# Decoder layer on one core: fills, loads, gelus and row stores in another order

## Chip, cores, metric

One core of one Trainium2 chip runs the whole program. The metric is device microseconds of one execution. Engines are named as in the profile: PE (TensorE), DVE (VectorE), ACT (ScalarE), POOL (GpSimd), SP (SyncE, which here issues most of the DMAs).

## What is computed

A decoder layer over 32 sequences of 128 tokens of width 128, with 16 heads of 8: causal self-attention, cross-attention over 120 context rows, then a mixture of 8 experts of which each token uses 2.

```
x = layernorm(x + attn(x, x, x, causal), g1, b1)
x = layernorm(x + attn(x, ctx, ctx), g2, b2)
p = softmax(x @ router_w + router_b); best two experts, weights softmax(top two p)
x = layernorm(x + sum_k w_k * (gelu(x @ w1[e_k] + b1[e_k]) @ w2[e_k] + b2[e_k]), g3, b3)
```

## The kernel before

Two blocks of code follow one another, with all engines meeting between them: `attention` and `mixture`.

**Attention** works on 64 units, one sequence in one of the two attentions each, in software-pipelined slots n from -11 to 66. Each engine has its own written-out list per slot, cut in four quarters u = 0..3. Four sequences are a group. For a group, PE turns and projects the source (`turn_source`, `project_keys`, `project_queries`), ACT, DVE and POOL in turn split the result into three bf16 parts (`keys_first`, `keys_rest` L1006, `keys_second`, `keys_third`; the same for queries, L1011), SP stores the parts to DRAM (`store_keys`, `store_queries`) and reads them back spread over partitions (`pack`, tiles `k_pack` and `q_pack`, a ring of five). Each unit has its natural scores (`scores`, L649 adds the mask by a matmul, L658) and row maxima on DVE (L947) four slots (LEAD) ahead of its slot; in its slot it gets the turned scores (L665), exponentials on ACT (L832), the causal selection on POOL (L1125), and later values (L687), turning back and output rows (L694 to L703), residual and statistics on DVE (L987 to L1000). Groups end in a layer norm: deviation on POOL (L1150 to L1155), scaling on ACT (L855), gain and bias on POOL (L1172, L1177). Slots -4 to -1 have natural scores only.

`k_pack` needs ones in spare partitions: DVE fills them, six memsets before slot -11 and four at slot -6 (L936). POOL sets up constants and the frames of `v_ext` (L1099). SP issues the weight loads in three lists: first, early, late (18 loads behind slot -11's place, waited for at slot 0 by ACT, PE and POOL).

**Routers.** The tokens are routed in four parts (`Router`): `first` (12 tiles of 128 tokens) and `second` (8 tiles) inside attention, `third` (8) and `fourth` (4) inside mixture. A router turns x2, takes logits on PE, shifts them on DVE (`shift_logits`), exponentials on ACT (`exp_logits`), picks the two best on DVE (`choose_best`, `choose_second`), counts on PE (`counts`), works out places on DVE (`places`, L264 to L279), weights (`exp_gap` on ACT, `weigh` L285 to L287 on DVE), and stores each tile's rows twice to `rows_dram`, sorted by expert, by indirect DMAs from POOL (`scatter`, L304). The second router's places stand at quarter (60, 0), ahead of `add_residual` at (60, 1); its eight pairs of stores stand at (60, 1) to (63, 3).

**Mixture** runs 39 blocks of 256 rows: rows in (`load_first`, `load_late`, L1381, L1389), turn (L1443), up (L1453), gelu on ACT (L1522), down (L1463), bias and share on DVE (`finish`, L1589 to L1598), indirect store on POOL (L1691, L1698). PE's body for block j turns block j+2, does up of j+1 and down of j. Blocks 0 to 11 use rows of the first two routers. Blocks 12 to 38 wait, on SP, for the late table, for the pads (`padded`: nine stores) and for the fourth router's stores:

```
            sp.wait_ge(table_done, 1)
            sp.wait_ge(padded, 16 * (E_ + 1))
            fourth.await_(sp, "scattered", 16 * TOPK * GB)
            late_turns(sp, load_late)
```

Pads are rows of zeros behind each expert's rows: one store of 910 KB (L1400) behind block 4's load, and eight of 130 KB (L1394), two behind each load of blocks 8 to 11, the first of which waits for `last_count` (L1606), which DVE gives behind `finish` of block 3, when `fourth` has its counts. DVE zeroes the pad tile (L1637) ahead of `third.choose_best`. `closing` is the layer norm of the last cross group, finished inside mixture. In the end SP reads all results back in eight groups, and PE, DVE, ACT and POOL add and normalise them.

## Time and profile before

| | |
|---|---|
| three runs | 670.54, 676.65, 672.2 us, median 672.2 us |
| the profiled execution | 676.79 us, its span 675.0 us |
| PE busy | 550.7 us (82%) |
| DVE busy | 377.1 us (56%) |
| ACT busy | 369.2 us (55%) |
| POOL busy | 373.4 us (55%) |
| mean granted TensorE clock | 0.872 |

[...] Busy time is a mean over stages with different limits. In the rows below a time in brackets is what the engine sat idle before the instruction, with what released it; SPq is the SP queue's issue of a DMA.

### The profile page before, as it was taken

The page shows a single profiled execution, that of the slowest core. Times are in us where ns is not written, and L with a number is a line of the kernel's source. Part 1 is how long each engine was busy: PE and PEld are TensorE (multiplying, and loading weights), DVE is VectorE, ACT ScalarE, POOL GpSimd, SP SyncE. Part 2 cuts the span into 40 slices and gives each one's busy share as a digit, 9 for nine tenths or more (in the row PEclk, how much of TensorE's full clock was granted, in tenths as well). Part 3 has the DMA queues.
Part 4 walks back from the last instruction along what each step waited for, and adds up shares of the span by engine and source line. Part 5 has one row for each costly group of instructions (what it writes and reads, how often), then busy time and mean ns, then how long its engine had stood idle before and what let it go on. Part 6 is the DMA issues. An engine that isn't in the chain of part 4 may idle for free. (4 is left out here: it accounts for less than half of the span.)

```text
span 675.0 us, 17748 instructions
## 1 busy us (share of the span) xinstructions
PE 550.7 (82%) x6028; PEld 401.5 (59%) x6067; DVE 377.1 (56%) x1106; ACT 369.2 (55%) x823; POOL 373.4 (55%) x521
## 2 busy tenths in 40 slices
PE   3698998788888987888888778747888999999490
PEld 1245554555655555556565456536788999999230
DVE  7745666566766675765775547525552434343182
ACT  2216676676776686676666557424844444444052
POOL 4206766765448356464338752663377377755274
PEclk9557999899998998999667876767889999999795
DMA  4964564766777688758544420106445555553542
GB/s 124 268 151 107 160 140 120 162 162 156 137 183 169 124 183 233 150 124 165 94 117 122 134 72 3 38 29 163 106 131 163 140 162 155 158 149 102 177 143 73
DMA packets 128165, 91.95 MB, mean 136 GB/s; under 512 B 26360, under 2 KB 117752, under 8 KB 128088
## 3 DMA queue, kind: packets, MB, share of 16 engines
q1 hardware_dynamic: 123544, 81.56, 50.7%
q0 software_dynamic: 4544, 9.38, 4.1%
q8 instruction: 46, 0.75, 0.5%
q14 instruction: 31, 0.25, 0.1%
HBM read 52.14 MB, written 38.24 MB: 134 GB/s over the span
## 5 line engine op out<-in xcount | busy, mean ns | idle before, releaser
L947 DVE TENSOR_REDUCE row_max<-bank 128x4 f32<-128x512 f32 (+1 forms) x256 | 166.8, 669 | 137.5 <-PE bank L658 132.1
L832 ACT ACTIVATE probs<-bank 128x512 f32<-128x512 f32 (+1 forms) x256 | 148.8, 594 | 64.4 <-PE bank L665 60.2
L658 PE MATMUL bank<-k_pack,q_pack 48*128 48x128 bf16 (+1 forms) x1024 | 107.2, 234 | 25.8 <-issue 8.1
L1125 POOL TENSOR_SCALAR_AFFINE_SELECT probs<-probs 128x512 f32<-128x512 f32 x128 | 80.3, 635 | 71.1 <-ACT probs L832 70.6
L658 PEld LDWEIGHTS bank<-k_pack,q_pack 48*128 48x128 bf16 x1024 | 63.8, 101 | 87.0 <-issue 72.5
L665 PE MATMUL bank<-q_pack,k_pack 50*128 50x128 bf16 (+1 forms) x1024 | 107.8, 237 | 0.4 <-ACT probs L832 0.4
L1522 ACT ACTIVATE hidden<-bank,b_all 128x256 f32<-128x256 f32 x156 | 64.8, 472 | 64.0 <-PE bank L1453 63.1
L1463 PE MATMUL bank<-w_all,hidden 128*128 x624 | 79.0, 282 | 7.9 <-ACT hidden L1522 7.1
L1463 PEld LDWEIGHTS bank<-w_all,hidden 128*128 128x128 f32 x624 | 78.1, 198 | 10.6 <-issue 8.8
L1453 PE MATMUL bank<-x_t,w 128*128 128x256 f32 x312 | 75.9, 387 | 0.0
L1698 POOL DMA_INDIRECT result_dram<-result,where x54 | 51.7, 958 | 35.1 <-DVE result L1598 23.8
L665 PEld LDWEIGHTS bank<-q_pack,k_pack 50*128 50x128 bf16 (+1 forms) x1024 | 69.7, 122 | 2.3 <-issue 0.8
L1453 PEld LDWEIGHTS bank<-x_t,w 128*128 128x128 f32 x312 | 57.8, 196 | 6.6
L1589 DVE TENSOR_TENSOR plain<-bank,b_all 128x256 f32<-128x256 f32 x39 | 16.6, 425 | 69.1 <-PE bank L1463 66.2
L687 PE MATMUL bank<-probs,v_ext_cross 120*32 120x128 f32 x1024 | 41.8, 314 | 7.5 <-DVE summed_cross L987 5.0
L649 PE MATMUL bank<-mask,ident_b 128*128 128x512 bf16 x90 | 38.8, 431 | 4.8 <-DMA q_pack<-q_dram 4.7
L687 PE MATMUL bank<-probs,v_ext_self 128*32 128x128 f32 x1024 | 36.2, 284 | 3.9 <-DVE summed_self L987 1.5
L687 PEld LDWEIGHTS bank<-probs,v_ext_cross 120*32 120x32 f32 x1024 | 31.4, 125 | 13.3 <-issue 5.6
L1140 POOL TENSOR_TENSOR k_parts<-k_res,k_parts 128x512 bf16<-128x512 f32 (+1 forms) x16 | 18.0, 1127 | 38.0 <-ACT k_parts L806 38.0
L844 ACT ACTIVATE values<-bank 128x256 f32<-128x256 f32 x64 | 24.5, 383 | 26.2 <-PE bank L687 26.2
L694 PE MATMUL bank<-ident,values 128*128 128x128 f32 x128 | 31.2, 329 | 9.1 <-ACT values L844 8.9
L1133 POOL CAST max_parts<-row_max 128x32 bf16<-128x32 f32 x32 | 6.8, 211 | 47.9 <-DVE row_max L947 47.9
(333 smaller groups left out, 991.0 us busy)
## 6 DMA issues: line engine op xcount, KB each, us to landing
q_pack<-q_dram SPq DMA_DIRECT2D x64, 192.0 KB, 4.8
w<-in_L_xattn_e_w SPq DMA_DIRECT2D x39, 256.0 KB
q_dram<-q_parts SPq DMA_DIRECT2D x16, 384.0 KB, 3.2
k_pack<-k_dram SPq DMA_DIRECT2D x32, 192.0 KB, 4.2
k_pack<-k_dram SPq DMA_DIRECT2D x32, 180.0 KB, 3.9
q_dram<-q_parts SPq DMA_DIRECT2D x16, 256.0 KB, 3.7
f_y<-result_dram SPq DMA_DIRECT2D x16, 256.0 KB, 6.1
x_rows<-rows_dram SPq DMA_DIRECT2D x27, 130.0 KB
```

Of the source, the lines that this page charges most:

```text
L649: nc.tensor.matmul(bank[:], ident_b[:], mask[:].rearrange("p h k -> p (h k)"), start=True, stop=False)
L658: mm = nc.tensor.matmul(bank[:, i * keys_n:(i + 1) * keys_n], q_pack[r0:r0 + ROWS, r_n, a, j_n * SQ:(j_n + 1) * SQ], k_pack[r0:r0 + ROWS, ...
L665: mm = nc.tensor.matmul(t_bank[u % 2][0:keys, i * SQ:(i + 1) * SQ], k_pack[r0:r0 + ROWS + SHIFT, r, a, j * keys:(j + 1) * keys], q_pack[r0 ...
L687: mm = nc.tensor.matmul(o_bank[k % 2][32 * j:32 * j + 32, SQ * side:SQ * (side + 1)], flat[:, at:at + 32], probs[0:keys, k % 2, PROB_SLOT[ ...
L694: mm = nc.tensor.transpose(o_bank[k % 2][:, 256 + 128 * side:384 + 128 * side], values[:, k % 2, side], ident[:])
L832: nc.scalar.activation(probs[0:keys, n % 2, 4 * u:4 * u + 4].rearrange("p h q -> p (h q)"), t_bank[u % 2][0:keys, :], ACT.Exp, scale=SCORE ...
L947: v.tensor_reduce(row_max[:, h % 2, j, NAT_SIDE[u], 4 * (u // 2):4 * (u // 2) + 4], n_bank[u % 2][:, 0:4 * keys].rearrange("p (h k) -> p h ...
L1125: gp.affine_select(out=p, in_=p, compare_op=ALU.is_ge, fill=0.0, base=0, pattern=[[0, 4], [1, SQ]], channel_multiplier=-1).then_inc(select ...
L1453: nc.tensor.matmul(hb[2 * i + c // 2][:, c % 2 * BLK:(c % 2 + 1) * BLK], w1[r][:, c * 128:(c + 1) * 128], xt[i][:], start=True, stop=True) ...
L1463: mm = nc.tensor.matmul(yb[i][:, a * D:(a + 1) * D], hid[i][:, c, a * 128:(a + 1) * 128], w2[:, bass.ds(e, 1), c, :].rearrange("p a d -> p ...
L1522: nc.scalar.activation(hid[i][:, c, :], hb[2 * i + c // 2][:, c % 2 * BLK:(c % 2 + 1) * BLK], ACT.Gelu, bias=b1[:, bass.ds(e, 1), c]).then ...
L1698: gp.indirect_dma_start(result_dram, bass.IndirectOffsetOnAxis(ap=where[r][:, a:a + 1], axis=0), res[r][:, a, :], None).then_inc(placed[r] ...
```

## The change

- **Start.** The ones of `k_pack` and the frames of `v_ext` are filled by POOL: two whole ring slots before slot -11, three at slot -7, the frames at slots -4 and -3. DVE fills nothing. The list of loads is divided anew: four loads (LATE) stay at slot -11, twelve go out over slots -2 to 2, and are waited for at slots 6 to 8. `load_x(2)` and `load_context(0)` move to slots -6 and 2. An exponential on one column stands at the head of ACT's list. PE does 14 matmuls of 128x512 (the mask) ahead of slot -4.
- **Last attention slots.** The second router's places are cut in two, the second half with the weights at (60, 2). Its stores begin at (60, 3) instead of (60, 1), leave (62, 3) out and end at (64, 3) instead of (63, 3). The gain and bias of the last group but one go to DVE at (64, 3). POOL no longer waits for the stores at the end; SP and POOL do at the head of mixture.
- **Mixture.** `third` is routed to the end ahead of block 0's `finish`, `fourth` one block earlier at each step; `fourth.turn` stands ahead of `up` of block 0. The gaps' exponentials are a power on POOL, `third`'s ahead of all its stores, `fourth`'s behind eight of them. `fourth`'s exponentials on ACT go behind the gelus of blocks 0 and 1, and each exponential is followed by a gelu on one column. The pad tile is zeroed behind `finish` of block 2; the store of 910 KB goes behind block 8's load.

The diff, cut to its core (declarations and renamed loads left out):

```diff
+    def power_gap(self, e):
+        pool = self.nc.gpsimd
+        self.await_(pool, "gap_done", 1)
+        pool.tensor_tensor(self.w1["egap"][:], e, self.w1["gap"][:], ALU.pow).then_inc(self.sems["gap_exped"], 1)
...
-    def places(self, counts):
+    def tile_starts(self, counts):
...
-        link(v.tensor_tensor(w8["pos"][:], w8["within"][:], ahead[now][:], ALU.add))
+        self.starts = ahead[now]
+
+    def places(self):
+
+        v, w8, link = self.nc.vector, self.w8, self.link
+        link(v.tensor_tensor(w8["pos"][:], w8["within"][:], self.starts[:], ALU.add))
...
+    LAST_SCORED = UNITS - LEAD - 4
+    SECOND_STORES = ((60, 3), (61, 1), (61, 3), (62, 1), (63, 1), (63, 3), (64, 1), (64, 3))
...
+            (rest_loads if (k, w) == (CROSS, "wv") else into).append((tile[k][:], t[f"L0_xattn_{p}_{w}"]))
...
+        rest_loads.append((ln_g_rows[k][:], t[f"L0_xattn_ln{k + 1}_g"].partition_broadcast(128)))
+        (late_loads if k == SELF else rest_loads).append((ln_b_rows[k][:], t[f"L0_xattn_ln{k + 1}_b"].partition_broadcast(128)))
...
+        rest_loads.append((tile[CROSS][:], t[f"L0_xattn_ca_{w}"]))
...
+    REST_AT, REST_SLOTS, WARM = -2, 5, 14
...
-                sp.wait_ge(k_ones, 2 * (h + 1))
+                sp.wait_ge(k_ones, h + 1)
...
-                    sp.dma_start(dst, src).then_inc(late_in, 16)
-                load_x(2)
-                load_context(0)
+                    sp.dma_start(dst, src).then_inc(early_in, 16)
             for i, kind, g in groups_at(TURN_AT, n + 3):
-                if kind == SELF and g > 2:
+                if kind == SELF and g >= 2:
                     load_x(g)
-                if kind == CROSS and g > 0:
+                if kind == CROSS:
                     load_context(g)
...
+            if REST_AT <= n < REST_AT + REST_SLOTS:
+                for dst, src in rest_loads[n - REST_AT::REST_SLOTS]:
+                    sp.dma_start(dst, src).then_inc(rest_in, 16)
...
-                pe.wait_ge(late_in, LATE_LOADS)
+                pe.wait_ge(rest_in, REST_LOADS)
...
+                for i in range(WARM):
+                    nc.tensor.matmul(n_bank[i % 2][:], ident_b[:], mask[:].rearrange("p h k -> p (h k)"), start=True, stop=True)
...
+        act.wait_ge(ident_done, 1)
+        nc.scalar.activation(exp_seen[:], ident[:, 0:1], ACT.Exp)
         act.wait_ge(first_in, FIRST_LOADS)
         for n in SLOTS_:
-            if n == 0:
-                act.wait_ge(late_in, LATE_LOADS)
+            if n == 7:
+                act.wait_ge(rest_in, REST_LOADS)
...
-        def ones(r):
-            for r0 in (32, 96):
-                v.memset(k_pack[r0:r0 + 32, r].rearrange("p a t -> p (a t)"), 1.0).then_inc(k_ones, 1)
...
+        def last_gain(l, g):
+            x = x2_all[:, GB * g:GB * (g + 1), :]
+            over = lambda tile: tile[:].unsqueeze(1).to_broadcast([128, GB, D])
+            dve.wait_ge(z_done, l + 1)
+            v.tensor_tensor(x, x, over(ln_g_rows[CROSS]), ALU.mult).then_inc(gain_done, 1)
+            dve.wait_ge(gain_done, l + 1)
+            v.tensor_tensor(x, x, over(ln_b_rows[CROSS]), ALU.add).then_inc(x2_done, 1)
...
-                r1.places(counts_first)
+                r1.tile_starts(counts_first)
+                r1.places()
                 r1.weigh()
             if (n, u) == (58, 0):
                 r2.shift_logits()
@@ -1039,7 +1065,9 @@
                 r2.choose_second()
             if (n, u) == (60, 0):
                 r1.await_(dve, "scattered", 16 * TOPK * FIRST_TILES)
-                r2.places(counts_early)
+                r2.tile_starts(counts_early)
+            if (n, u) == (60, 2):
+                r2.places()
...
-        for r in range(3):
-            ones(r)
         dve.wait_ge(first_in, FIRST_LOADS)
         for n in SLOTS_:
-            if n == -6:
-                for r in range(3, RING):
-                    ones(r)
             if n == -4:
                 dve.wait_ge(early_in, EARLY_LOADS)
                 spread(SELF)
-                dve.wait_ge(late_in, LATE_LOADS)
                 spread(CROSS)
+            if n == 8:
+                dve.wait_ge(rest_in, REST_LOADS)
...
+                if u == 3:
+                    for l, kind, g in closed_at(n - 5):
+                        if n - 5 >= LAST_SCORED:
+                            last_gain(l, g)
...
-        for kind in (SELF, CROSS):
-            gp.memset(v_ext[kind][:].rearrange("p b h w -> p (b h w)"), 0.0).then_inc(pool_step, 1)
...
-        pool.wait_ge(pool_step, 3)
-        for kind in (SELF, CROSS):
+
+        def values_frame(kind):
+
+            gp.memset(v_ext[kind][:].rearrange("p b h w -> p (b h w)"), 0.0).then_inc(pool_step, 1)
+            pool.wait_ge(pool_step, 2 + kind)
             gp.memset(v_ext[kind][:].rearrange("p b h w -> p (b h) w")[:, :, 24:25], 1.0).then_inc(v_zeroed, 1)
+
+        def ones(r):
+            gp.memset(k_pack[:, r].rearrange("p a t -> p (a t)"), 1.0).then_inc(k_ones, 1)
...
-            if 60 <= n < 64 and u in (1, 3):
-                second_router.scatter([2 * (n - 60) + u // 2])
-
+            if (n, u) in SECOND_STORES:
+                second_router.scatter([SECOND_STORES.index((n, u))])
+
+        ones(0)
+        ones(1)
         for n in SLOTS_:
+            if n == -7:
+                for r in range(2, RING):
+                    ones(r)
+            if n in (-4, -3):
+                values_frame(n + 4)
             if n == 0:
                 pool.wait_ge(consts, CONSTS)
-                pool.wait_ge(late_in, LATE_LOADS)
+                pool.wait_ge(early_in, EARLY_LOADS)
+            if n == 8:
+                pool.wait_ge(rest_in, REST_LOADS)
...
-                        gain(l, kind, g)
+                        if n - 5 < LAST_SCORED:
+                            gain(l, kind, g)
...
-        second_router.await_(pool, "scattered", 16 * TOPK * GB * (SECOND_TILES // GB))
...
+        gp.memset(self.euler[:], EULER).then_inc(self.step, 1)
...
-                if is_block(n, r, 4):
+                if is_block(n, r, 8):
...
+            early_router.await_(sp, "scattered", 16 * TOPK * SECOND_TILES)
...
-                    if is_block(n, r, 1):
-                        third.counts()
-                    if is_block(n, r, 3):
-                        wait(pe, plain_done, 2)
-                        fourth.counts()
                     up(*follower(n, r))
                 if is_block(n, r, 0):
-                    fourth.logits(0)
+                    third.counts()
                     fourth.await_(pe, "shift_done", 1)
                 if is_block(n, r, 1):
                     third.await_(pe, "counts_read", 1)
+                if is_block(n, r, 2):
+                    wait(pe, plain_done, 2)
+                    fourth.counts()
...
-            up(0, 0)
             pe.wait_ge(closing.done, 1)
             fourth.turn(0)
+            up(0, 0)
+            third.await_(pe, "shift_done", 1)
+            fourth.logits(0)
...
-                    third.exp_gap()
+                    fourth.exp_logits()
+                    nc.scalar.activation(gelu_seen[:], closing.minus_half[:, 0:1], ACT.Gelu)
                     fourth.copy_rows(0, 0)
                     fourth.copy_rows(0, 1)
-                if j == 3:
-                    fourth.exp_gap()
...
+            third.exp_logits()
             copy_first(0)
             copy_first(1)
-            third.exp_logits()
+            fourth.copy_turned(0)
+            nc.scalar.activation(gelu_seen[:], closing.minus_half[:, 0:1], ACT.Gelu)
             for g in range(THIRD_GROUPS):
                 third.copy_rows(g, 0)
-            fourth.copy_turned(0)
-            fourth.exp_logits()
...
-                    third.places(counts_third)
-                    third.weigh()
-                if is_block(n, r, 1):
                     fourth.choose_best()
                     fourth.choose_second()
+                if is_block(n, r, 1):
+                    fourth.tile_starts(count_all)
+                    fourth.places()
+                    fourth.weigh()
                 if is_block(n, r, 2):
-                    fourth.places(count_all)
-                    fourth.weigh()
+                    v.memset(pad[:, :, :, 0:D], 0.0).then_inc(consts, 1)
+                    v.memset(pad[:, :, :, SHARE:ROW], 0.0).then_inc(consts, 1)
...
-            v.memset(pad[:, :, :, 0:D], 0.0).then_inc(consts, 1)
-            v.memset(pad[:, :, :, SHARE:ROW], 0.0).then_inc(consts, 1)
             third.choose_best()
             fourth.shift_logits()
             third.choose_second()
+            third.tile_starts(counts_third)
+            third.places()
+            third.weigh()
...
+            third.power_gap(closing.euler[:])
...
-            third.scatter(range(THIRD_TILES))
+            early_router.await_(pool, "scattered", 16 * TOPK * SECOND_TILES)
+            third.scatter(range(GB))
+            fourth.power_gap(closing.euler[:, 0:GB])
+            third.scatter(range(GB, THIRD_TILES))
```

## Rows read from the trace of the kernel before

**Rows 1.** Windows: us, busy us (x) of PE, PEld, DVE, ACT, POOL, PE clock, DMA share, GB/s.
```profile
26.80:44.00 17.20, 16.24 (x69) 6.90 (x71) 9.16 (x16) 3.15 (x6) 2.76 (x4) 0.50 0.71 166
44.00:58.40 14.40, 13.57 (x80) 7.22 (x81) 7.54 (x14) 5.26 (x10) 5.26 (x8) 0.50 0.62 174
58.40:120.00 61.60, 54.72 (x822) 33.41 (x831) 40.64 (x95) 42.08 (x88) 44.19 (x70) 1.00 0.56 136
120.00:300.00 180.00, 153.86 (x2380) 104.09 (x2394) 116.91 (x295) 129.88 (x288) 103.29 (x167) 0.97 0.73 163
300.00:400.00 100.00, 80.62 (x1063) 57.51 (x1063) 60.07 (x171) 60.10 (x135) 58.56 (x83) 0.78 0.54 123
...
519.50:629.00 109.50, 107.13 (x744) 100.53 (x744) 41.95 (x168) 46.74 (x112) 68.99 (x72) 1.00 0.51 142
```

**Rows 2.** The timeline of the first 27 us: start us, us, engine, line.
```profile
1.26 1.76 DVE L936 MEMSET k_pack<- 32x2048 bf16 x1 [1.14 <-PEq L1759]
...
2.81 1.79 POOL L1099 MEMSET v_ext_self<- 128x2048 f32 x1
...
5.08 1.28 ACT L795 ACT_TABLE_LOAD   x1 [4.95 <-PE bank L590]
...
9.19 0.69 ACT L801 ACTIVATE k_parts<-bank,bk_self 128x512 bf16<-128x512 f32 x1 [2.23 <-PE bank L602]
...
14.29 0.75 DVE L1006 SCALAR_TENSOR_TENSOR k_res<-bank,bk_self,k_parts 128x512 f32<-128x512 f32 x1
...
26.82 0.59 PE L649 MATMUL bank<-mask,ident_b 128*128 128x512 bf16 x1 [4.71 <-DMA q_pack<-q_dram]
```

**Rows 3.** Groups by line of DVE from 26.8 to 44 us, row maxima of natural scores.
```profile
L947 DVE TENSOR_REDUCE row_max<-bank 128x4 f32<-128x512 f32 x12 | 8.3, 691 | 5.5 <-PE bank L658 5.5
```

**Rows 4.** ACT's timeline at slot 0, the first turned scores' exponentials.
```profile
51.95 0.60 ACT L832 ACTIVATE probs<-bank 128x512 f32<-128x512 f32 x1 [2.48 <-PE bank L665]
```

**Rows 5.** Timelines of DVE, PE, POOL and ACT, last slots of attention.
```profile
420.60 0.96 DVE L264 COPY first_ahead<-counts_first 128x8 f32<-128x8 f32 x1
...
423.77 0.22 DVE L273 TENSOR_TENSOR first_pos<-first_within,first_ahead 128x64 f32<-128x64 f32 x1
...
426.11 1.94 PE L687 MATMUL bank<-probs,v_ext_cross 120*32 120x128 f32 x32 [4.58 <-DVE summed_cross L987]
...
426.58 1.10 POOL L304 DMA_INDIRECT rows_dram<-early_rows,second_slot  x1 [3.70 <-DVE early_rows L287]
...
441.64 0.24 POOL L1150 TENSOR_SCALAR var_eps<-mean_var 128x4 f32<-128x4 f32 x1
...
442.27 1.04 POOL L1153 TENSOR_TENSOR rstd<-var_eps,minus_half 128x4 f32<-128x4 f32 x1
...
443.63 0.88 ACT L855 ACTIVATE x_all<-summed_cross,offset,rstd 128x128 f32<-128x128 f32 x2 [4.00 <-POOL offset L1155]
```

**Rows 6.** Timelines of PE, DVE, POOL and SP, first thirteen blocks of mixture.
```profile
455.36 1.94 PE L167 MATMUL bank<-ident,x_all 128*128 128x128 f32 x8 [1.90 <-PEq L1747]
...
462.99 3.26 DVE L1637 MEMSET pad<- 128x3840 f32 x1 [0.75 <-issue]
...
466.92 0.22 DVE L237 TENSOR_REDUCE third_best<-third_prob 128x8 f32<-128x64 f32 x1
...
473.60 3.78 PE L1463 MATMUL bank<-w_all,hidden 128*128 x16 [5.27 <-ACT hidden L1522]
...
482.70 1.09 POOL L304 DMA_INDIRECT rows_dram<-third_rows,third_slot  x1 [20.55 <-DVE third_rows L287]
...
495.69 0.16 DVE L1606 CAST pad_row<-pad_at 1x8 int32<-1x8 f32 x1
...
517.15 0.40 SPq L1389 DMA_DIRECT2D x_rows<-rows_dram  x1
...
519.50 0.44 PE L1443 MATMUL bank<-ident,x_rows 128*128 128x128 f32 x2 [2.15 <-DMA x_rows<-rows_dram]
```

**Rows 7.** DMA issues from 455 to 530 us: KB each, median us to landing.
```profile
rows_dram<-pad SPq DMA_DIRECT2D x1, 910.0 KB, 8.8
```

30 lines of the change are left out of this document (15 added, 15 removed).

## Prediction

> **What bounds the kernel now.** I read the windows view first, to see which engine paces which stage and at what clock; then the timelines of the start, of the last attention slots and of the first blocks of mixture, since the diff touches these three; then the chain of waits there. The reader is to see three things. From 26.8 to 58.4 us PE is busy 29.8 of 31.6 us at half clock, DVE only 16.7 [rows 1]: the first scores are paced by a slow PE. Before that nothing is paced by PE: its first score waits 4.71 us for `q_pack` [rows 2]. In the blocks from 519.5 us on PE is busy 107 of 109.5 us at full clock [rows 1], so the end of mixture follows the turn of block 12 by a fixed time, and what mixture gains is what that turn gains. The middle, 58 to 400 us, is untouched: what slot 0 gains is passed on to it.
>
> **Start, up to the first score.** DVE fills `k_pack` with memsets of 1.76 us, one each 2.25 us; six stand ahead of `keys_rest`. Its input is there when ACT ends L801 at 9.9, but L1006 starts at 14.29: 4.4 us lost to fills [rows 2]. The change takes them off DVE. The table load (1.28 us, behind the first turning at 5.08) is drawn forward by the exponential on one column: 1.28 us more on the same chain [rows 2]. Sum 5.7 us at L1006. The queries' parts follow the keys' by the same steps, and so do the stores; the last link, store, read back, landing, I leave as long as it was. Against this, POOL now fills: 2048 elements a partition took it 1.79 us [rows 2], so two ring slots end near 8.5 us, ahead of the first `keys_third` near 10. The other three (5.5 us) stand behind the first queries, from 13.5 to 19, and hold `keys_third` of group 1 by some 2 us; it is needed by slot 0, over 10 us later. I take 5.4 us: first score at 21.4 instead of 26.82 [rows 2]. Bounds: 4.0 (landing slower by its own 1.4) and 6.5 (fewer loads ahead of it). The row gives the table load 1.28 us. [...]
>
> **Start, clock.** The first exponential of slot 0 comes at 51.95 [rows 4], 25.1 us behind the first score. At full clock PE's share of these would halve: 29.8/2 = 14.9 for the whole 31.6 us, 12 for 25.1; DVE's 16.7 us give 13.3, the row maximum of 0.69 us being the pace [rows 1, 3]. Adding 4 to 5 us of links that do not overlap (projection, parts, the shift's way over DRAM) I take 18, so 7 us gained. [...] The scores alone did not raise the clock in 31.6 us; from 58.4 to 300 the same kind of work kept it, with a mean of 0.97 to 1.00 [rows 1]: once up, it tends to stay. [...] The twelve moved loads cost SP some 0.5 us each over five slots in which it waits for others: nothing, at most 1 us if that cover is gone.
>
> **Last attention slots.** `places` and `weigh` hold DVE from 420.60 on, and PE waits 4.58 us for the residual behind them, until 426.11 [rows 5]. Cut at L273 (423.77), the residual goes ahead of 1.9 us: PE gains 1.9. The stores then start near 427.2 (426.58 before; the weights come some 0.6 us later). Twelve stood ahead of the deviation, which started at 441.64; now eight do: 427.2 + 8 x 1.26 = 437.3, the deviation (2.0 us) ends at 439.3, and ACT, which waited 4.00 us until 443.63, goes on at 439.4 [rows 5]. Its own work arrives at 437.7, so it still waits. The sum of both is 4.2 us. The eight remaining stores end on POOL near 450.0 (439.4 and eight times 1.26, with the start of the first), about where the meeting of the engines ahead of mixture, 455.36 before [rows 6], comes to lie: the gain that left POOL makes room for them, and DVE, which waits for PE at that point, takes it. Bounds: 2.0 (POOL's end or DVE's gain becomes last) and 6.0 (PE also keeps its clock).
>
> **Mixture.** Times from its first matmul, 455.36 [rows 6]. SP must now see the second router's stores land, 1.0 us behind the start; the first rows come at +4.7, still ahead of the logits' end at +5.4. Then `fourth.turn` (behind `closing`, +7.0), up of block 0 (+8.3 to 11.4), `fourth`'s logits (+12.4), no wait for an exponential, no 5.27 us idle ahead of down of block 0 [rows 6]. DVE has no 3.26 us memset ahead of `choose_best`; 16 small steps of 0.25 us (0.22 and the link) and places and weights of 3.5 us bring `third` to +18.5, its stores to +19.4, against +27.3 (482.70) [rows 6]. Down of block 3 ends at +29.7 instead of +39.2. So far 9.5 us. But block 12 needs `last_count`, and that is a chain on DVE: `fourth.weigh` waits for the power, which stands on POOL behind eight stores: 19.4 + 10.1 = +29.5, power 1.04 us [rows 5] +30.5, weights +31.1. DVE stands from about +27 and behind it wait `finish` of block 2 (0.9), the pad memset (3.3 [rows 6]) and `finish` of block 3 (0.95): `last_count` at +36.8 against 495.85 - 455.36 = +40.5 [rows 6]. From `last_count` to the late load SP took 21.3 us (eight pads between three loads, then their landing), and 2.35 more to the turn [rows 6]. That stays: turn of block 12 at +60.4 instead of +64.1, 3.7 us. Of that I take off 0.9 us (PE idles up to 8 us there, in pieces; the down of a block at half clock took 3.78 us [rows 6], half of it lost) and 1 us for the 910 KB store, which took 8.8 us to land [rows 7] and now lies just ahead of the pads. 1.8 us are left. Bounds: -2 (a full block cold and 2 us more of SP) and 9.5 (the chain is not as long as I make it). `fourth`'s stores land near +53: under this wait.
>
> **Sum.** 5.4 + 7.0 + 4.2 + 1.8 = 18.4 us. Against the profiled execution's own 676.8 us that is 658.4; this execution was 4.6 us above the median of the runs shown, 672.2, so for runs I forecast 653.8, said as 654.
>
> **Rivals.**
> - *The clock does not hold through the first scores.* [...] For it: 31.6 us of scores at 0.50 [rows 1]. Then 5.4 + 4.2 + 1.8 = 11.4, so 661. [...] Chance 0.25.
> - *Block 12 is not held by the pads' chain* (DVE's wait for the power is short or SP catches up): the 9.5 us pass through, 646. For it: PE has the rest of mixture to itself. Against: the 2.15 us wait at 519.50 already ends with that load [rows 6]. Chance 0.10.
> - *The ramp's gain is given back* by slots that wait for DRAM round trips instead: 4.2 + 1.8, or with some of it 8 us, 664 to 666. Chance 0.15.
> - *Slower: the middle runs at its slow pace for longer.* In 300 to 400 us PE did 10.6 matmuls a us at a clock of 0.78, in 120 to 300 13.2 at 0.97 [rows 1]. If the new start shifts stalls so that 120 to 300 runs like 300 to 400, its 180 us become 224: 44 more, 26 above the gains, 698. It decides (1% slower) when 100 us of the 180 turn slow. Against it: nothing in the middle is edited. Chance 0.05.
>
> **Chances and range.** Forecast 0.45, the rivals as above. 1% (6.7 us) is about what a measurement of this kernel can tell from no change. Faster: 0.45 + 0.25 + 0.10 and a little of the third rival, less the tails: 0.83; within 1% 0.12; slower 0.05. The range runs from the second rival's 645 to the third's 667 and leaves out the slow one and the tails.
>
> **What would show it.** L1006 near 8.6 us; first score near 21.4; PE clock 1.00 from before 25 us, first exponential of slot 0 near 39; PE's wait in the slot of the second router's places 2.7 us; deviation of the last group but one some 2 us sooner against its slot; `third`'s stores 19 us behind mixture's first matmul; a long idle of DVE ahead of `fourth.weigh`; `last_count` at +37; turn of block 12 at +60 with PE idle before it. Clock 0.50 up to 50 us would prove the first rival, block 12 at +55 the second.

## The result and the profile after

| | kernel before | changed kernel |
|---|---|---|
| time, median of 17 runs each | 673.2 us | 663.7 us |
| ratio to before | | 0.9864, 95% interval 0.9839 to 0.9890 |
| the profiled execution, span | 675.0 us | 663.4 us |
| first score (PE) | 26.82 | 21.43 |
| first exponential of slot 0 (ACT) | 51.95 | 46.52 |
| exponential of slot 16 / slot 56 | 147.35 / 394.56 | 140.08 / 385.89 |
| mixture's first matmul | 455.36 | 444.32 |
| from it to the turn of block 12 | 64.14 | 62.54 |
| from there to the end | 155.5 | 156.5 |

Ratios, here and below, are of the fast runs alone: executions more than 1.5% above the fastest of their kernel are left out of them, but not out of the medians.

18.4 us were forecast; 9.5 were measured between the medians and 11.6 between the two traces. The 11.6 are, in order of time: 5.4 up to the first score, 0 up to slot 0, 1.8 from there to slot 16, 1.4 to slot 56, 2.4 to the mixture's first matmul, 1.6 to block 12, and 1.0 given back behind it. (From block 12 to the end the traces of this case take between 155.2 and 158.5 us, so that last 1.0 is not told from chance.)

The windows view of the changed kernel, to be held against [rows 1] (us, busy us (x) of PE, PEld, DVE, ACT, POOL, PE clock, DMA share, GB/s; the PE clock is the granted one, as a share of full speed):

```profile
14.00:17.70 3.70, 3.69 (x16) 1.37 (x14) 2.37 (x3) 1.74 (x3) 3.70 (x3) 1.00 1.00 225
17.70:21.40 3.70, 0.00 (x0) 0.00 (x0) 0.00 (x0) 0.00 (x0) 3.70 (x3) 0.93 1.25 192
21.40:46.50 25.10, 23.66 (x102) 10.51 (x104) 13.06 (x21) 3.60 (x6) 5.51 (x10) 0.50 0.90 190
46.50:58.40 11.90, 11.11 (x171) 6.77 (x175) 8.39 (x14) 8.81 (x18) 8.88 (x15) 0.93 0.50 142
...
506.90:614.00 107.10, 107.10 (x746) 100.49 (x743) 42.90 (x171) 46.59 (x112) 64.20 (x67) 1.00 0.50 139
```

The granted clock was 1.00 under the 14 matmuls and 0.93 on average in the 3.7 us after them, in which PE did nothing: it fell to 0.50 at 20.9 us, before the first score. The whole stretch from the first score to slot 0 ran at 0.50, as before. The mixture from block 12 on is PE's alone, 107.10 of 107.10 us.

The timelines of ACT, DVE and PE at the start [rows 2, 4]:

```profile
0.76 1.28 ACT L908 ACT_TABLE_LOAD   x1 [0.63 <-PEq L1809]
...
8.64 0.75 DVE L1031 SCALAR_TENSOR_TENSOR k_res<-bank,bk_self,k_parts 128x512 f32<-128x512 f32 x1 [8.52 <-ACT k_parts L820]
...
14.50 3.19 PE L775 MATMUL bank<-mask,ident_b 128*128 128x512 bf16 x14
21.43 0.61 PE L667 MATMUL bank<-mask,ident_b 128*128 128x512 bf16 x1 [3.75 <-DMA q_pack<-q_dram]
...
46.52 0.60 ACT L851 ACTIVATE probs<-bank 128x512 f32<-128x512 f32 x1 [2.42 <-PE bank L683]
```

The table load and `k_res` came where they were forecast (8.6 us), and the first score at 21.4. But the 14 matmuls ran at 0.23 us each, ended at 17.69, and left PE idle for 3.75 us. The first score's matmul of the mask took 0.61 us, as it did at 0.50 in the kernel before; at 1.00 it takes 0.39 (`dense14_2`, below).

The last attention slots and the meeting of the engines, timelines of PE, POOL and ACT [rows 5]:

```profile
415.07 1.30 PE L705 MATMUL bank<-probs,v_ext_cross 120*32 120x128 f32 x20 [2.68 <-DVE summed_cross L1004]
...
417.96 1.10 POOL L315 DMA_INDIRECT rows_dram<-early_rows,second_slot  x1 [4.21 <-DVE early_rows L298]
...
427.96 0.24 POOL L1182 TENSOR_SCALAR var_eps<-mean_var 128x4 f32<-128x4 f32 x1
...
431.63 0.87 ACT L874 ACTIVATE x_all<-summed_cross,offset,rstd 128x128 f32<-128x128 f32 x2
...
439.73 0.96 POOL L315 DMA_INDIRECT rows_dram<-early_rows,second_slot  x1 [0.30 <-issue]
444.32 1.94 PE L168 MATMUL bank<-ident,x_all 128*128 128x128 f32 x8 [4.81 <-PEq L1797]
444.32 0.24 POOL L1275 TENSOR_SCALAR closing_var_eps<-closing_mean_var 128x4 f32<-128x4 f32 x1 [3.63 <-POOLq L1797]
```

PE's wait for the residual shrank by 1.9 us (4.58 to 2.68), the deviation started behind eight stores, and ACT no longer waits for it. What then comes last is POOL: the mixture starts 3.63 us behind the end of its last store, while PE sits idle for 4.81 (1.90 before).

The first blocks of the mixture, timelines of PE, POOL, DVE and SP [rows 6]:

```profile
459.33 2.05 PE L1508 MATMUL bank<-w_all,hidden 128*128 x16 [0.73 <-ACT hidden L1567]
...
462.94 1.09 POOL L315 DMA_INDIRECT rows_dram<-third_rows,third_slot  x1 [2.81 <-DVE third_rows L298]
...
472.90 1.05 POOL L203 TENSOR_TENSOR fourth_egap<-euler,fourth_gap 128x4 f32<-128x4 f32 x1
...
473.98 0.17 DVE L296 TENSOR_SCALAR fourth_den<-fourth_egap 128x4 f32<-128x4 f32 x1 [2.91 <-POOL fourth_egap L203]
...
476.84 3.26 DVE L1674 MEMSET pad<- 128x3840 f32 x1 [0.75 <-issue]
...
481.09 0.37 DVE L1650 CAST pad_row<-pad_at 1x8 int32<-1x8 f32 x1
...
503.45 0.40 SPq L1433 DMA_DIRECT2D x_rows<-rows_dram  x1
...
506.86 0.38 PE L1488 MATMUL bank<-ident,x_rows 128*128 128x128 f32 x2
```

The third router's stores start 18.6 us behind the first matmul (27.3 before), down of block 0 at 15.0 (18.2 before), and the count is written at 37.1 (40.5 before): `fourth_egap` stands behind eight stores and DVE waits 2.91 us for it. The late load follows the count by 22.0 us (21.3 before). The turn of block 12 follows the load by 3.4 us (2.35 before), and has no idle time ahead of it: here PE came to it with its own work, 1.1 us later than a step of 2.35 us behind the load would have had it. In `after_again`, a second trace of this kernel, PE waited 0.82 us for the load.

### The profile page after: what moved, and what is told of

It is laid out like the page before. It is cut to its first block and busy times, and to the rows that moved or that the text cites. A ratio compares the mean times of both kernels' runs of the same rounds, so it can differ in the third digit from the quotient of the medians.

```text
span 663.4 us, 17772 instructions
## 1 busy us (share of the span) xinstructions
PE 549.8 (83%) x6042; PEld 399.5 (60%) x6081; DVE 362.2 (55%) x1098; ACT 366.0 (55%) x822; POOL 382.6 (58%) x527
## 5 line engine op out<-in xcount | busy, mean ns | idle before, releaser
L1508 PEld LDWEIGHTS bank<-w_all,hidden 128*128 128x128 f32 x624 | 76.5, 194 | 4.3 <-issue 2.4
L1508 PE MATMUL bank<-w_all,hidden 128*128 x624 | 77.2, 278 | 1.6 <-ACT hidden L1567 1.5
L1498 PEld LDWEIGHTS bank<-x_t,w 128*128 128x128 f32 x312 | 58.3, 197 | 6.8
L705 PEld LDWEIGHTS bank<-probs,v_ext_cross 120*32 120x32 f32 x1024 | 32.1, 128 | 11.5 <-ACT probs L851 5.2
L705 PEld LDWEIGHTS bank<-probs,v_ext_self 128*32 128x32 f32 x1024 | 28.2, 115 | 8.7 <-issue 5.5
L1165 POOL CAST max_parts<-row_max 128x32 bf16<-128x32 f32 x32 | 6.8, 211 | 45.2 <-DVE row_max L964 45.1
```

The lines of the kernel that those rows point to most:

```text
L705: mm = nc.tensor.matmul(o_bank[k % 2][32 * j:32 * j + 32, SQ * side:SQ * (side + 1)], flat[:, at:at + 32], probs[0:keys, k % 2, PROB_SLOT[ ...
L1498: nc.tensor.matmul(hb[2 * i + c // 2][:, c % 2 * BLK:(c % 2 + 1) * BLK], w1[r][:, c * 128:(c + 1) * 128], xt[i][:], start=True, stop=True) ...
L1508: mm = nc.tensor.matmul(yb[i][:, a * D:(a + 1) * D], hid[i][:, c, a * 128:(a + 1) * 128], w2[:, bass.ds(e, 1), c, :].rearrange("p a d -> p ...
```

## Experiments

Each table gives the median, the ratio to before with its interval, and marks of the one profiled execution: slot 0 is the start of its first exponential; "count", "late load" and "block 12" (its turn) are counted from the mixture's first matmul.

### 1. What the clock does in the first scores

The fill's length is one number (`WARM`, 14 in the change). "Denser" adds a second matmul of the mask ahead of the first one in `scores`, for the slots that have natural scores only; the first result is overwritten:

```
 if kind_n == SELF:
+    if not main:
+        nc.tensor.matmul(bank[:], ident_b[:], mask[:]..., start=True, stop=True)
     nc.tensor.matmul(bank[:], ident_b[:], mask[:]..., start=True, stop=False)
```

`warm0`, no fill.

> The changed kernel without its 14 matmuls of the mask before the first score. Theory A (the clock that they raised was taken back in the 3.75 us without a matmul that follow them, so they bought nothing): slot 0's first exponential stays at 46.5 us within 0.3, and the time stays within 1 us of the changed kernel's 663.7. Theory B (the fill is what lets the clock rise at about 48 us rather than later, so the exponentials from slot 1 on are 7 us ahead because of it): the clock rises later, slot 16's exponentials come some 2 to 7 us later than in the changed kernel, and the time is 666 to 671.

`warm30`, and again as `thin30_2`.

> 30 matmuls of the mask instead of 14: at 0.23 us each at 1.00, 16 more take 3.6 us and fill the 3.75 us in which TensorE waits for the first q_pack. Theory A (the idle time took the clock back): the granted clock stays at 1.00 past the first score at 21.4 us, the first exponential of slot 0 comes about 7 us before 46.5 (as the same stretch took in the rows at full clock), and the time is 656 to 660. Rival (the scores of slots -4 to -1, without the second kind of score beside them, don't hold the clock, with or without idle time ahead): the clock falls to 0.50 soon after the first score, slot 0 gains 0 to 2 us, and the time is 661 to 664.

> 30 matmuls and the scores as they are, once more. If the scores themselves let the clock fall: 0.30 us in most of 25 to 42 us again, slot 0 at 44 to 47 us, ratio 0.982 to 0.986. If the first trace was one of several outcomes: 0.22 us throughout and slot 0 near 39 us.

`warm30_dense`, and again as `dense30_2`.

> As with 30 matmuls, and in slots -4 to -1 each self-attention quarter has a second matmul of the mask ahead of its scores (16 more, 0.23 us each at 1.00 and 0.43 to 0.6 at 0.50). If the idle time alone decides: the clock is at 1.00 as with 30 alone, and the 16 cost up to 3.7 us, so slot 0 is 0 to 3.7 us later than there. If the scores alone are too thin to hold the clock, but denser ones do: clock 1.00 here and not with 30 alone, slot 0 some 3 to 6 us before 46.5. If neither: clock 0.50, slot 0's exponential at 50 to 56 us, time 664 to 672.

> 30 matmuls and denser scores once more. If the two together hold the clock from one execution to the next: the score matmuls of slots -4 to -1 take 0.22 us and the mask's 0.39 us throughout (0.30 and 0.61 at the low level), slot 0's exponential at 39.5 to 41.5 us, and the ratio to before is 0.976 to 0.980. If the first two traces were luck: 0.30 and 0.61 us in a part of the stretch, slot 0 at 44 us or later.

`warm14_dense`, and again as `dense14_2`.

> The changed kernel with its 14 matmuls, and the second mask matmul in the self-attention quarters of slots -4 to -1. The two runs with 30 matmuls showed that these scores alone let the clock fall (slot 0's exponential at 46.65 us) and the denser ones hold it (39.72). If the 3.75 us idle time matters too, the clock falls after it and must be won back: slot 0 at 43 to 47 us. If density alone decides: slot 0 at 39.5 to 41 us and a time of 656 to 658.

> 14 matmuls, 3.75 us without one, denser scores, once more. Its only trace showed the clock at the low level from 20.9 to 48.3 us and slot 0 at 50.57, yet its median was 657. If the idle time takes the clock back each time: 0.30 us score matmuls again in most of the stretch, slot 0 near 50 us, and a ratio above that with 30, at 0.983 to 0.990. If it does so in some executions only: 0.22 us through the stretch, slot 0 near 40 us, ratio 0.976 to 0.980.

`warm0_dense`.

> The changed kernel with no matmuls ahead of the first score, but the denser scores in slots -4 to -1. If dense scores raise the clock by themselves: 1.00 from about 25 to 35 us on, slot 0's exponential at 41 to 44 us, time 657 to 661. If they only hold a clock that is already up: 0.50 up to slot 0, whose exponential comes 4 us later than with 14 matmuls and thin scores, at about 50 us, time 664 to 668.

`after_again`, the changed kernel.

> The changed kernel itself, for a second trace of its clock and a direct comparison. If the fall of the clock after the first scores is what these scores do to it: 0.50 again in most of 25 to 40 us, slot 0's exponential between 44 and 47 us, never near 39.7, with the rise anywhere from 37 to 48 us. If the first trace was an outlier: clock 1.00 through the ramp and slot 0 near 39.7. Time 662 to 665.

| kernel | fill | scores | PE idle before first score | slot 0 | median | ratio |
|---|---|---|---|---|---|---|
| changed | 14 | as they are | 3.75 | 46.52 | 663.7 | 0.9864 (0.9839 to 0.9890) |
| after_again | 14 | as they are | 3.35 | 45.72 | 660.1 | 0.9835 (0.9784 to 0.9885) |
| warm0 | 0 | as they are | 6.17 | 45.70 | 660.1 | 0.9845 (0.9774 to 0.9916) |
| warm30 | 30 | as they are | none | 46.65 | 663.3 | 0.9816 (0.9749 to 0.9883) |
| thin30_2 | 30 | as they are | 0.30 | 45.64 | 661.9 | 0.9897 (0.9840 to 0.9954) |
| warm0_dense | 0 | denser | 4.77 | 51.71 | 666.7 | 0.9890 (0.9839 to 0.9941) |
| warm14_dense | 14 | denser | 2.91 | 50.57 | 657.1 | 0.9758 (0.9707 to 0.9809) |
| dense14_2 | 14 | denser | 1.45 | 39.65 | 658.1 | 0.9778 (0.9714 to 0.9842) |
| warm30_dense | 30 | denser | none | 39.72 | 657.6 | 0.9777 (0.9719 to 0.9836) |
| dense30_2 | 30 | denser | none | 41.30 | 661.0 | 0.9844 (0.9788 to 0.9899) |

The mean duration of matmuls of one shape went with the level of the clock, 0.50 or 1.00. First the groups by line of PE from 25 to 38 us in `thin30_2`:

```profile
L667 PE MATMUL bank<-mask,ident_b 128*128 128x512 bf16 x9 | 5.5, 614 | 0.0
L676 PE MATMUL bank<-k_pack,q_pack 48*128 48x128 bf16 x35 | 5.4, 305 | 0.0
```

and the same view of `warm30_dense` (L669 is the mask's matmul that the kernel has anyway, L668 the added one):

```profile
L668 PE MATMUL bank<-mask,ident_b 128*128 128x512 bf16 x12 | 4.6, 387 | 0.0
L669 PE MATMUL bank<-mask,ident_b 128*128 128x512 bf16 x12 | 4.5, 379 | 0.0
L678 PE MATMUL bank<-k_pack,q_pack 48*128 48x128 bf16 x44 | 4.3, 219 | 0.0
```

The same score takes 305 ns in the one, whose clock was mostly 0.50, and 219 in the other at 1.00, the mask 614 and 387. The windows view of `thin30_2` shows the fall itself:

```profile
17.70:21.40 3.70, 3.54 (x17) 1.40 (x15) 1.09 (x2) 0.00 (x0) 3.70 (x3) 1.00 1.25 168
21.40:25.00 3.60, 2.79 (x20) 1.36 (x20) 2.54 (x4) 0.63 (x1) 0.96 (x3) 0.93 1.26 173
25.00:38.00 13.00, 12.54 (x52) 5.13 (x50) 6.23 (x9) 1.20 (x3) 2.94 (x5) 0.50 0.72 192
```

and that of `warm30_dense` that it held:

```profile
21.40:25.00 3.60, 3.29 (x25) 1.33 (x24) 2.55 (x4) 0.63 (x1) 1.29 (x3) 1.00 1.26 165
25.00:38.00 13.00, 12.54 (x78) 5.04 (x77) 8.77 (x13) 2.54 (x5) 3.63 (x6) 1.00 0.90 229
```

In 25 to 38 us PE is busy 12.54 us in both, and does 78 matmuls in the one and 52 in the other: the busy share doesn't show the pace here. From 21.40 to 25.00 us PE did 20 matmuls in `thin30_2`, busy for 2.79 us, and the clock fell within that stretch (0.93); in `warm30_dense` it did 25, busy for 3.29 us, and the clock stayed at 1.00.

The fall is not peculiar to 30 matmuls. The windows view of `stores_up` (section 3), whose start and scores are those of the changed kernel, but whose 14 matmuls happened to begin at 16.23 us and left 0.61 us idle before the first score at 21.11:

```profile
21.10:25.20 4.10, 3.42 (x25) 1.59 (x25) 3.13 (x5) 0.63 (x1) 1.75 (x4) 1.00 1.26 176
25.20:42.30 17.10, 16.50 (x63) 6.57 (x63) 8.24 (x13) 2.64 (x5) 3.46 (x5) 0.50 0.86 197
```

Timelines of PE in `warm14_dense` and in `dense14_2`, the same kernel twice:

```profile
14.50 3.19 PE L777 MATMUL bank<-mask,ident_b 128*128 128x512 bf16 x14
20.60 0.39 PE L668 MATMUL bank<-mask,ident_b 128*128 128x512 bf16 x1 [2.91 <-DMA q_pack<-q_dram]
20.82 0.38 PE L669 MATMUL bank<-mask,ident_b 128*128 128x512 bf16 x1
21.14 0.57 PE L678 MATMUL bank<-k_pack,q_pack 48*128 48x128 bf16 x4
21.63 0.61 PE L668 MATMUL bank<-mask,ident_b 128*128 128x512 bf16 x1
```

```profile
16.35 3.19 PE L777 MATMUL bank<-mask,ident_b 128*128 128x512 bf16 x14
21.00 0.39 PE L668 MATMUL bank<-mask,ident_b 128*128 128x512 bf16 x1 [1.45 <-DMA q_pack<-q_dram]
21.23 0.38 PE L669 MATMUL bank<-mask,ident_b 128*128 128x512 bf16 x1
21.54 0.39 PE L678 MATMUL bank<-k_pack,q_pack 48*128 48x128 bf16 x4
21.86 0.39 PE L668 MATMUL bank<-mask,ident_b 128*128 128x512 bf16 x1
```

No row shows the stretch from the first score to slot 0 at full clock: the 7 us expected of `warm30` are the prediction's estimate. A mask at 0.50, expected at 0.43 to 0.6 us, took 0.61 to 0.63 us in `warm14_dense`, where the second started 0.40 to 0.43 us behind the first; at 1.00 it was 0.38 to 0.39 us, and 0.22 to 0.23 from start to start.

What follows:
- Where the scores stayed as they are, the clock was at the low level (0.50) by 30 us in every trace taken: the changed kernel twice, fills of 0 and 30, and the four kernels of the next groups that have this start and these scores. The idle time before the first score was short in six of these nine: none (`warm30`), 0.30 (`thin30_2`), 0.61 (`stores_up`), 0.79 (`gap4_pad`), 1.05 (`start_alone`) and 1.51 us (`gap4`). In all six the clock was at 1.00 at the first score and fell 2.1 to 4.1 us later, under the scores. So filling the idle time alone bought nothing, and the rival that the idle time alone is the cause falls.
- The clock fell with idle time too. In the changed kernel it was at 0.50 from the first score on, behind 3.75 and 3.35 us of idle time (two traces). With denser scores it held behind none or 1.45 us of idle time (three traces here, two more below) and fell behind 2.91 us, at 21.2 us, one quarter into the scores. That last is one trace, of the slowest of the kernel's four executions (663.2 us; the others took 653.2 to 658.1), and slot 0 at 50.57 was later than either expectation had it.
- Denser scores did not raise the low clock soon: with no fill the scores took 0.30 us and the mask 0.59 to 0.64 up to 49.6 us, and slot 0 came at 51.71. There they cost 6.0 us against `warm0` (45.70), and where the clock held (all five traces: 39.65 to 42.45) they gained 4 to 7 against the changed kernel's 46.52, although they are more work.
- The fill of 14 matmuls by itself bought nothing that can be told from chance: slot 0 is at 45.70 without it (one trace), and with it, in six traces with these scores, at 46.52, 45.72, 45.67, 44.15, 43.92 and 41.52. The three early ones had 0.61 to 1.05 us of idle time, and their clock was back at 1.00 at 37.7 to 42.4 us, ahead of slot 0. The ratios with and without it are alike.
- Whether the 14 matmuls begin at 14.50 (`warm14_dense`) or at 16.35 us (`dense14_2`) changes from one execution to the next, and with it the idle time. That can be why denser scores behind 14 matmuls have as low a median as behind 30, although the clock fell in one of the two traces; the other executions left no trace.
- In time, the gain of denser scores is less clear than in the traces: with 30 matmuls 0.9777 and 0.9844 with denser scores, 0.9816 and 0.9897 without. Both pairs differ by 0.004 to 0.005, some 3 us, but each pair's intervals overlap. Taken together, the four runs of denser scores behind a fill have a mean ratio of 0.979 and the four of scores as they are behind a fill 0.985. The difference of 0.006 is larger than the 0.004 that their intervals leave if they are combined as independent ones, an estimate.

### 2. The parts of the change alone

`start_alone` is the kernel before with the start's edits (loads, fills, early table load, 14 matmuls), `tail_mixture` the kernel before with all others.

> The kernel before with the start of the change alone: k_pack filled on GpSimd, the two loads split and reordered, the early table load, the 14 matmuls. The last attention slots and the mixture are as before. If the parts add up: slot 0's exponential at 46.5 us, slots 32 and 47 ahead by 7.3 and 7.7 us, the mixture's first matmul at 455.36 - 7.5 = 447.9, and 64.1 us from there to the turn of block 12; time 665 to 666. If the start is given back further on (a wait for a transfer or a store in slots 57 to 63 that does not move): the mixture's first matmul at 450 to 455, time 668 to 673.

> The kernel before with the change's last slots and mixture alone; the start is as before. If the parts add up: slot 0's exponential at 51.95 us as before, slot 56's exponential to the mixture's first matmul 58.4 us (60.8 before), 61.2 to 62.5 us from there to the turn of block 12 (64.1 before), and a time 4 to 5 us below before (667 to 668). If the tail's gain needs the earlier start, or the mixture's later pads collide: within 2 us of before.

| kernel | slot 0 | slot 16 to 56 | slot 56 to mixture | block 12 | median | ratio |
|---|---|---|---|---|---|---|
| before | 51.95 | 247.2 | 60.8 | 64.1 | | 1 |
| start_alone | 41.52 | 245.6 | 60.4 | 63.9 | 663.7 | 0.9888 (0.9843 to 0.9933) |
| tail_mixture | 52.31 | 242.6 | 58.3 | 62.0 | 665.1 | 0.9895 (0.9863 to 0.9928) |
| changed | 46.52 | 245.8 | 58.4 | 62.5 | 663.7 | 0.9864 (0.9839 to 0.9890) |

In the traces the second part does alone what it does in the whole: 2.4 to 2.5 us ahead of the mixture and 1.6 to 2.2 up to block 12 are its own, and `start_alone` shows neither. By the medians the two gain 8.1 and 6.3 us, against before's 671.8 and 671.4 on the same chips; that is 4.9 more than the whole. Each of the two intervals is 4 to 6 us wide, so whether the parts take something from each other stays open. In `start_alone` the clock fell at 24.1 us too, but was back at 37.7 us, and slot 0 came 5.0 us sooner than in the changed kernel with the same code. The stretch from slot 16 to 56 has the same code everywhere and took between 242.3 (`warm0`) and 249.0 us (`gap4`, below): one trace can't tell 3 us there.

### 3. The meeting of the engines

```
-SECOND_STORES = (..., (61, 3), (62, 1), (63, 1), (63, 3), (64, 1), (64, 3))
+SECOND_STORES = (..., (61, 3), (62, 1), (62, 3), (63, 1), (63, 3), (64, 1))
```

> The second router's last four row stores move up to slots (62, 3), (63, 1), (63, 3), (64, 1). In the changed kernel the mixture's first matmul starts 3.63 us after the last of them ends, as it starts 3.65 us after GpSimd's last operation in the kernel before. Theory (the meeting of the engines ends a fixed 3.6 us after GpSimd's last operation): that matmul comes 2 to 3 us sooner relative to TensorE's own end in the attention (439.5 there; 4.8 us before the matmul), 2 to 3 us in place of 4.8, unless TensorE's end plus about 1.9 binds; time 661 to 662. Rival (the stores moved up delay the deviation in slot 63 as much): TensorE's own end moves back by the 1 to 2 us that are won.

It took 664.7 us, ratio 0.9873 (0.9798 to 0.9949). Timeline of POOL in `stores_up`:

```profile
430.09 0.24 POOL L1182 TENSOR_SCALAR var_eps<-mean_var 128x4 f32<-128x4 f32 x1
...
439.17 0.96 POOL L315 DMA_INDIRECT rows_dram<-early_rows,second_slot  x1 [0.30 <-issue]
443.76 0.24 POOL L1275 TENSOR_SCALAR closing_var_eps<-closing_mean_var 128x4 f32<-128x4 f32 x1 [3.63 <-POOLq L1797]
```

in `start_alone`, where the gain still stands on POOL behind the stores:

```profile
434.35 1.26 POOL L1179 TENSOR_TENSOR x_all<-x_all,closing_add 128x512 f32<-128x512 f32 x1
439.26 0.24 POOL L1244 TENSOR_SCALAR closing_var_eps<-closing_mean_var 128x4 f32<-128x4 f32 x1 [3.65 <-POOLq L1758]
```

and in the kernel before:

```profile
450.45 1.26 POOL L1177 TENSOR_TENSOR x_all<-x_all,closing_add 128x512 f32<-128x512 f32 x1
455.36 0.24 POOL L1233 TENSOR_SCALAR closing_var_eps<-closing_mean_var 128x4 f32<-128x4 f32 x1 [3.65 <-POOLq L1747]
```

The next stage starts 3.63 or 3.65 us behind POOL's last operation, be it a store or an addition. This holds in all 18 traces of this case, while PE's own last operation ends anywhere from 1.90 (before) to 4.82 us (`dense30_2`) before the next stage. From the first store to the meeting it is 26.4 us in the changed kernel and 26.2 with the stores moved up, since POOL waits there for nothing that the profile shows (4.9 us in 15 pieces in the changed kernel, none over 0.6) and only swaps their order with the deviation; before, and in `start_alone`, it is 28.8, and the two steps of the gain, 1.26 and 1.28 us, account for that difference. Moving the stores did what the rival said: the deviation came 2.5 us later behind the first store (430.09 - 417.55 against 427.96 - 417.96), PE ended its attention 2.1 us later, and the meeting stayed. What sends these engines on only 3.6 us behind POOL is not shown.

### 4. The chain to block 12

```
-third.scatter(range(GB));  fourth.power_gap(closing.euler[:, 0:GB]);  third.scatter(range(GB, THIRD_TILES))
+third.scatter(range(2));   fourth.power_gap(closing.euler[:, 0:GB]);  third.scatter(range(2, THIRD_TILES))
```

is `gap4`. `gap4_pad` has in addition the two memsets of `pad` ahead of `third.shift_logits()` instead of behind `finish` of block 2, and `all_three` and `all_three_2` are `gap4_pad` with 30 matmuls and denser scores.

> The last router's power on the gap goes behind 4 instead of 8 of the third router's stores. In the changed kernel VectorE waited 2.91 us for it. Theory: the last count comes 2.9 us sooner (34.2 us after the mixture's first matmul instead of 37.1), the turn of block 12 comes 2.5 to 3 us sooner (about 59.7 after that matmul instead of 62.5), and the time is 660.5 to 661.5. Rival (TensorE, not VectorE, sets when the blocks before it finish, or the row stores set the late load): the last count gains under 1 us or the turn stays at 62 to 62.5, and the time is unchanged, 663 to 664.

> As with the power after 4 stores, and the two memsets of pad go ahead of the third router's first step on VectorE, where it waits 9.3 us for TensorE. Theory (the chain to the last count sets block 12): the last count comes another 3.3 us sooner, 31 to 31.5 us after the mixture's first matmul, the late load at about 54 (59.1 in the changed kernel, 57.1 with the power moved), the turn of block 12 at about 57, the time 657 to 659. Rival 1 (the fourth router's row stores, which end 49.8 us after that matmul, and their landing hold the late load): the late load stays at 57 or more. Rival 2 (the memset slows GpSimd's closing steps, which run beside it): the first up of block 0 and all behind it come 1 to 3 us later, and nothing is gained.

> The changed kernel with 30 matmuls and the denser scores of slots -4 to -1, the fourth router's power behind 4 stores, and pad's memsets at the mixture's start. If the two mechanisms add up and the clock holds again: granted clock 1.00 from 17.7 to 58 us, slot 0's exponential at 39.5 to 40 us, the turn of block 12 at 57.5 to 58.5 us after the mixture's first matmul, and a time 5 to 8 us below the changed kernel on the same chip (654 to 657). If the clock that held in the one execution with 30 and denser scores was luck: slot 0 at 44 to 47 us or later and a time of 659 to 662.

> All three edits once more, for the time against the kernels beside it. If the mixture's edits are worth what its trace showed (the turn of block 12 at 56.8 us after the mixture's first matmul, 61.0 to 62.5 without them): 3 to 4 us below the kernel with 30 and denser scores alone, ratio 0.970 to 0.976. If the end stage gives it back: ratio equal to that kernel's within 0.003.

| kernel | count | late load | block 12 | median | ratio |
|---|---|---|---|---|---|
| changed | 36.8 | 59.1 | 62.5 | 663.7 | 0.9864 (0.9839 to 0.9890) |
| after_again | 36.8 | 58.7 | 61.0 | 660.1 | 0.9835 (0.9784 to 0.9885) |
| gap4 | 34.7 | 57.1 | 60.7 | 663.0 | 0.9833 (0.9760 to 0.9907) |
| gap4_pad | 32.8 | 55.7 | 58.0 | 661.6 | 0.9853 (0.9800 to 0.9906) |
| all_three | 32.2 | 54.7 | 56.8 | 658.5 | 0.9816 (0.9778 to 0.9855) |
| all_three_2 | 32.2 | 54.8 | 57.1 | 653.3 | 0.9734 (0.9673 to 0.9794) |

("Count" is the start of L1650, L1652 in `all_three` and `all_three_2`.) Timelines of DVE, SP and PE in `gap4_pad`, whose mixture starts at 444.21:

```profile
445.04 3.26 DVE L1678 MEMSET pad<- 128x3840 f32 x1 [2.36 <-PEq L1796]
...
477.01 0.16 DVE L1650 CAST pad_row<-pad_at 1x8 int32<-1x8 f32 x1
...
499.88 0.40 SPq L1433 DMA_DIRECT2D x_rows<-rows_dram  x1
...
502.19 0.44 PE L1488 MATMUL bank<-ident,x_rows 128*128 128x128 f32 x2 [4.13 <-DMA x_rows<-rows_dram]
```

The count moved by 2.1 and then by 4.0 to 4.6 us, and the late load followed it: it came 2.0, 3.4, 4.4 and 4.3 us sooner than in the changed kernel. So this chain sets the late load. The turn of block 12 needs a longer look. In the other eleven traces with the change's mixture it lies between 61.0 and 62.8; `gap4`'s 60.7 can't be told from these, and there, as in the changed kernel's first trace, PE had no idle time ahead of the turn. With the memsets moved it is 56.8 to 58.0, below all of them, and PE waits for the load each time (4.13, 0.79 and 1.88 us).

What SP waited for last before that load, by the waits view of `all_three` and then of `all_three_2` (in total, times, longest):

```profile
SPq L93 <- DMA rows_dram<-fourth_rows,fourth_slot: 4.1, 1, 4.1
SPq L93 <- DMA rows_dram<-pad: 3.9, 1, 3.9
```

With the count at 32 the landing of the fourth router's stores came last in one of the two, and that of the pads in the other: the chain and these stores end together, and a still earlier count should not move the load. The count itself came at 32.8 and 32.2, not at the 31 to 31.5 that was expected for `gap4_pad`: DVE now waits 2.27 us for down of block 3 on PE ahead of it. In `gap4` the third router's gap came 0.7 us later than in the changed kernel, which is why its count gains 2.1 and not 2.9. The memset's 3.26 us are free at the mixture's start, where DVE waited for PE in any case (9.33 us in the changed kernel). In time, `gap4` and `gap4_pad` alone can't be told from the change. All edits together gave 0.9816 and 0.9734; the second's interval lies below that of the changed kernel, the first's overlaps it. That this version is faster than the change is likely, and how much is open: the first run is 1.6 us below `after_again` and the second 7.8 us below `dense30_2`, each measured in one batch on one chip.

## Why the prediction was wrong

**Start, up to the first score: right.** `k_res` at 8.64 (8.6 forecast), first score at 21.43 (21.4), 5.4 us.

**Start, clock: this step failed.** The prediction put 7.0 us on a clock that the 14 matmuls raise ahead of the scores, on the ground that once up the clock "tends to stay", since it stayed from 58 to 300 us. The change gained 0 between the first score and slot 0 (25.09 us against 25.13), and the first rival came true. In the five other traces with this start and these scores the same stretch gained 0.5, 0.5, 2.3, 2.3 and 4.0 us: never 7. The inference took two kinds of slots for one: from slot 0 on PE also has the turned scores and the weighted values, while in slots -4 to -1 it has the mask and four matmuls of 48 rows a quarter. In section 1 the clock fell from 1.00 to 0.50 under those alone, 2.1 to 4.1 us behind the first score, in six traces with none to 1.51 us of idle time ahead of it. Section 1 also shows that the size of the term was not far off: with the clock held, slot 0 came at 39.65 to 42.45 in five traces ("near 39" forecast), 4 to 7 us below the changed kernel's, with 16 more matmuls on the way. The 14 matmuls also ended before the data: they ran from 14.50 to 17.69 and left 3.75 us of idle time, in which the clock fell. But a fill of that time changed nothing by itself: slot 0 came at 46.65 in `warm30` and at 45.64 in `thin30_2`. In the changed kernel the clock fell 3.2 us into the idle time, and in `warm14_dense` 0.6 us behind 2.91 us of it. In `thin30_2` it fell 2.9 us behind a first score that had 0.30 us of idle time ahead of it, so such a wait was not the only thing that it fell with.

**Slot 0 to 56: not forecast.** The changed kernel won 1.8 us up to slot 16. Its clock rose at 48.2 us, 1.7 us behind slot 0's exponential, and the one before at 58.5, 6.5 us behind; that the 1.8 us come from this is the author's estimate. That moment moves by itself: it lay at 45.0 us in `after_again`, the same kernel, at 37.7 in `start_alone`, at 45.2 in `warm0` and at 53.2 in `warm30`. So these 1.8 us, and the 1.4 up to slot 56, need not be the change's.

**Last attention slots: the mechanism was there, and the term too large.** PE's wait shrank as forecast (4.58 to 2.68) and ACT stopped waiting, but 4.2 us became 2.4. The prediction added PE's and ACT's gains, and laid the end of POOL's stores, near 450.0, "about where the meeting of the engines" comes to lie, as if the meeting could come at once. It comes 3.6 us behind POOL: from its own 450.0 the meeting would have been near 453.7, 1.7 us gained. The first store kept its place (32.0 us behind slot 56's exponential before, 32.1 after), so the only gain was the 2.5 us of operations that left POOL. The lower bound of 2.0, "POOL's end or DVE's gain becomes last", was this case.

**Mixture: right up to the late load, and its size too.** Stores of the third router at 18.6 (19.4), the count at 37.1 (36.8), DVE's wait for the power there, block 12 at 62.5 (60.4 plus the 1.9 taken off): 1.6 us for 1.8. Of the 3.4 us by which the count came sooner, SP gave back 0.7 and the step from the load to the turn 1.1. One sign missed: PE was not idle before that turn, but came from its own work, in part at half clock (0.50 from 491.9 to 498.7 us). In eleven other traces with this mixture the turn was at 61.0 to 62.8, so 1.3 to 3.2 us gained. Section 4 shows the chain that the forecast named, up to the late load.

Sum of the terms as measured in the trace: 5.4 + 0 + 2.4 + 1.6 = 9.4 us for 18.4; the medians say 9.5. The range, 645 to 667, held the time. The gain came out at about half of the forecast because of the clock term above all (7.0 us for 0), and then of the meeting (4.2 for 2.4); that the medians agree with the sum of these terms to 0.1 us is luck, as the 3.2 us won between slot 0 and slot 56 and the 1.0 lost at the end are left out of it.

## What to carry to other kernels

Don't carry the clock of one loop over to another; read the duration of a matmul of known shape in the very stretch (here the mask's, 0.39 us at 1.00 and 0.61 at 0.50). Here the clock stayed at a mean of 0.97 to 1.00 from 58.4 to 300 us and fell from 1.00 to 0.50 in the slots just ahead of slot 0. A warm-up has to be tried with what follows it: behind 14 or 30 matmuls slot 0 came at 41.52 to 46.65 us with the scores as they are (45.70 with no fill), and with denser ones at 39.65 to 42.45, but for one trace at 50.57. And before gains of several engines are added ahead of a point where all engines meet, look for the one whose last operation that point follows, and at what distance: here it followed GpSimd's, 3.63 to 3.65 us behind, and only what left GpSimd counted.

## What the runs showed of the hardware

- The granted clock fell from 1.00 to 0.50 in the changed kernel at 20.9 us, 3.2 us into 3.75 us without a matmul; in `warm14_dense` at 21.2 us, 0.6 us behind 2.91 us without one; and in `warm30` at 25.9 us, 3.4 us behind a first score that had no idle time ahead of it, with 0.54 us of idle time in between.
- With denser scores, behind none or 1.45 us of idle time, it was 1.00 from the first score to slot 0 in five traces (`warm30_dense`, `dense30_2`, `dense14_2`, `all_three`, `all_three_2`). The same denser scores ran at the low level up to 49.6 us in `warm0_dense` (0.30 us a score, 0.59 to 0.64 a mask), and at a granted 0.50 from 21.2 to 48.5 us in `warm14_dense`.
- In all 18 traces the stage behind the meeting of the engines started 3.63 to 3.65 us after GpSimd's last operation.
- The power on GpSimd took 1.05 us on 128x4 and 1.66 us on 128x8 in the changed kernel.
- A caution on the profile, not on the chip: the windows views of `tail_mixture` (up to 53.9 us) and `warm0_dense` (up to 49.6 us) show the clock as 1.00 where a score takes 0.30 and a mask 0.61 us, most likely ahead of the trace's first record of the clock, and there the durations count.
